# Adjacency propagation: the sum of a block and its mirror is kept in SBUF and multiplied in place

## What was changed

The addition writes to the chunk's place in `s_store` in place of the PSUM bank, after the wait for that place, which `times_a` had. The multiplication reads and writes that place. TensorE waits for `summed` where it waited for `s_ready` before it writes a bank again.

```diff
-            def add_mirror(b, c):
+            def add_mirror(b, parity, c):
...
-                first = col0 // P
-                bank = mirror[:, mirror_bank(c), 0:width]
-                dve.tensor_tensor(bank, bank, w_blocks(m, k, first, KB), ALU.add).then_inc(summed, 1)
...
-                if k == 0:      # moved from times_a to add_mirror, unchanged
...
                     if u >= DOUBLED:
                         if due(count := (b - 1) * NB + UNIT_DONE[I, J]):
                             dve.wait_ge(back_used, count)
                     elif u == 0:
                         if due(count := (b - 1) * NB):
                             dve.wait_ge(back_used, count)
+                first, at = col0 // P, S_AT[parity, I, J, k]
+                dve.tensor_tensor(s_store[:, at:at + width], mirror[:, mirror_bank(c), 0:width], w_blocks(m, k, first, KB),
+                                  ALU.add).then_inc(summed, 1)
...
                 at, a0 = S_AT[parity, I, J, k], A_AT[I, J, k]
-                dve.scalar_tensor_tensor(out=s_store[:, at:at + width], in0=mirror[:, mirror_bank(c), 0:width],
-                                         scalar=1.0, in1=a_store[:, a0:a0 + width], op0=ALU.mult, op1=ALU.mult,
+                chunk = s_store[:, at:at + width]
+                dve.scalar_tensor_tensor(out=chunk, in0=chunk, scalar=1.0, in1=a_store[:, a0:a0 + width], op0=ALU.mult, op1=ALU.mult,
                                          accum_out=row_sums[:, KB * I + k, J:J + 1]).then_inc(s_ready, 1)
...
                 elif what == "chunk":
                     if due(count := (b - step_before) * NC + n + 1):
-                        pe.wait_ge(s_ready, count)
+                        pe.wait_ge(summed, count)
...
                 if has(q, -2):
-                    pe.wait_ge(s_ready, (q + 2) * NC + ring_before("y", bank)[1] + 1)
+                    pe.wait_ge(summed, (q + 2) * NC + ring_before("y", bank)[1] + 1)
```

More of the change, by code:

```diff
@@ L605, in _ @@
             dve.wait_ge(scale_landed, 16)
-            def add_mirror(b, c):
-                _, I, J, k, col0, width = CHUNKS[c]
+            def add_mirror(b, parity, c):
+                u, I, J, k, col0, width = CHUNKS[c]
                 m = LOAD_OF[I, J]
@@ L632, in times_a @@
                             dve.wait_ge(back_used, count)
+                first, at = col0 // P, S_AT[parity, I, J, k]
+                dve.tensor_tensor(s_store[:, at:at + width], mirror[:, mirror_bank(c), 0:width], w_blocks(m, k, first, KB),
+                                  ALU.add).then_inc(summed, 1)
+            def times_a(b, parity, c):
+                _, I, J, k, _, width = CHUNKS[c]
+                dve.wait_ge(summed, b * NC + c + 1)
+                if isinstance(b, int) and b == 0:
+                    dve.wait_ge(a_ready, c + 1)
                 at, a0 = S_AT[parity, I, J, k], A_AT[I, J, k]
-                dve.scalar_tensor_tensor(out=s_store[:, at:at + width], in0=mirror[:, mirror_bank(c), 0:width],
-                                         scalar=1.0, in1=a_store[:, a0:a0 + width], op0=ALU.mult, op1=ALU.mult,
+                chunk = s_store[:, at:at + width]
+                dve.scalar_tensor_tensor(out=chunk, in0=chunk, scalar=1.0, in1=a_store[:, a0:a0 + width], op0=ALU.mult, op1=ALU.mult,
                                          accum_out=row_sums[:, KB * I + k, J:J + 1]).then_inc(s_ready, 1)
@@ L731, in step @@
                 if has(b, 0):
-                    add_mirror(b, 0)
+                    add_mirror(b, parity, 0)
                 for c in range(NC):
@@ L735, in step @@
                         if c + 1 < NC:
-                            add_mirror(b, c + 1)
+                            add_mirror(b, parity, c + 1)
                         times_a(b, parity, c)
```

## The program it belongs to

```python
def _L0_gnn_ref(x, W, U, w_scale):          # x: 8 x 2048 x 64, W: 8 x 2048 x 2048, float32
    Ws = 0.5 * (W + jnp.swapaxes(W, -1, -2))
    A = jax.nn.sigmoid(U @ U.T)             # U: 2048 x 16
    K = Ws * A[None, :, :]
    deg = jnp.maximum(K.sum(axis=-1), EPS)
    d = jax.lax.rsqrt(deg)
    K = K * d[:, :, None] * d[:, None, :]
    return w_scale * jnp.einsum('bnm,bmc->bnc', K, x)

x = _layernorm(x + _L0_gnn_ref(x, adj, L0_gnn_U, L0_gnn_w_scale), axis=-1)
```

## Baseline

| | |
|---|---|
| median of 3 runs | 630.5 us (626.35 to 630.71) |
| profiled execution: own time, span | 630.27 us, 628.5 us |
| TensorE matmuls busy | 597.7 us (95%) |
| VectorE, GpSimd, ScalarE busy | 417.7, 329.4, 189.0 us |
| granted TensorE clock 0:80, then each 78 us | 0.62, 1.00, 1.00, 0.98, 1.00, 1.00, 1.00 |
| GpSimd busy, 158 to 548 us in stretches of 78 us | 49.95, 45.44, 52.08, 48.48, 48.68 us |
| stretch 236:314: TensorE, VectorE, GpSimd busy | 74.01, 56.59, 45.44 us |
| same stretch: multiplies of L634, all widths (without their accumulator reads) | 21.0 + 2.2 + 1.7 + 1.1 = 26.0 us |

### Its profile

The page is one execution under the profiler, slowest core; times in us unless marked ns, Lnnn a source line. Parts: engine busy times, 40 slices in busy tenths (PEclk is TensorE's granted clock), DMA queues, the critical chain, the costliest instruction groups (busy, mean ns, idle before and its releaser), DMA issues.

```text
span 628.5 us, 11868 instructions
## 1 busy us (share of the span) xinstructions
PE 597.7 (95%) x3558; PEld 322.2 (51%) x3558; DVE 417.7 (66%) x1103; ACT 189.0 (30%) x379; POOL 329.4 (52%) x296
## 2 busy tenths in 40 slices
PE   5999989999999999997999999997999999999993
PEld 4444445555555554654555564654556555545441
DVE  4666668675877488774877488674987488753122
ACT  4423322223222332222222332222222422224432
POOL 0455326552696458760696458761695368653100
PEclk9555599999999999998999999999999999999998
DMA  8788677974898859974899768976798679810100
GB/s 261 231 264 291 200 267 250 311 265 162 268 291 309 251 181 283 344 234 140 263 287 319 240 199 269 339 229 187 256 307 289 209 238 279 319 36 0 34 18 17
DMA packets 104972, 143.53 MB, mean 228 GB/s; under 512 B 39376, under 2 KB 39376, under 8 KB 104912
## 3 DMA queue, kind: packets, MB, share of 16 engines
q1 hardware_dynamic: 88208, 138.56, 67.7%
q10 hardware_dynamic: 16704, 4.20, 3.0%
HBM read 138.54 MB, written 4.19 MB: 227 GB/s over the span
## 4 chain that ended last, share of the span: by engine, by line
PE 86%; DMA 6%; DVE 4%; issue 3%; ACT 1%; SPq 0%; DVEq 0%
PE y L981 29%; PE mirror L926 24%; PE turned L968 16%; PE y L986 8%; DMA w_ring<-in_adj_dram 6%; PE mirror L960 2%; PE y L903 1%; PE mirror L937 1%; PE y L901 1%; PE turned L903 1%; DVE s_store L634 1%; DVE mirror L616 1%; PE turned L901 1%; PE mirror L950 1%; DMA res<-in_L_gnn_U_dram 1%
## 5 line engine op out<-in xcount | busy, mean ns | idle before, releaser
L572 POOL TENSOR_TENSOR colacc<-colacc,s_store 128x512 f32<-128x512 f32 (+3 forms) x221 | 235.5, 1066 | 101.1 <-DVE s_store L634 89.2
L616 DVE TENSOR_TENSOR mirror<-mirror,w_ring 128x512 f32<-128x512 f32 (+1 forms) x320 | 196.7, 616 | 99.1 <-PE mirror L926 91.0
L811 ACT ACTIVATE back<-turned 128x512 f32<-128x512 f32 (+3 forms) x288 | 144.5, 525 | 356.4 <-PE turned L968 355.6
L981 PE MATMUL y<-s_store,x_scaled 128*64 128x512 f32 (+3 forms) x640 | 219.1, 553 | 0.0
L926 PEld LDWEIGHTS mirror<-ident,w_ring 128*128 128x128 f32 x1088 | 126.1, 150 | 142.9 <-issue 73.7
L986 PE MATMUL y<-back,x_scaled 128*64 128x512 f32 (+3 forms) x576 | 199.3, 535 | 0.0
L926 PE MATMUL mirror<-ident,w_ring 128*128 128x128 f32 x1088 | 183.8, 301 | 12.6 <-issue 5.9
L634 DVE SCALAR_TENSOR_TENSOR s_store<-mirror,a_store 128x512 f32<-128x512 f32 (+1 forms) x320 | 191.6, 601 | 0.7 <-ACT a_store L781 0.7
L968 PE MATMUL turned<-ident,s_store 128*128 128x128 f32 x960 | 141.6, 276 | 0.5 <-issue 0.5
L968 PEld LDWEIGHTS turned<-ident,s_store 128*128 128x128 f32 x960 | 109.5, 141 | 34.5 <-ACT back L811 18.8
L563 POOL TENSOR_TENSOR colacc<-s_store 128x512 f32<-128x512 f32 (+1 forms) x32 | 36.4, 1138 | 123.3 <-DVE s_store L634 123.3
(11 more groups left out here) (70 smaller groups left out, 202.1 us busy)
## 6 DMA issues: line engine op xcount, KB each, us to landing
w_ring<-in_adj_dram SPq DMA_DIRECT2D x256, 512.0 KB, 6.1
x_in<-in_x_dram SPq DMA_DIRECT2D x8, 512.0 KB, 5.4
out_dram<-res ACTq DMA_DIRECT2D x7, 512.0 KB, 7.5
out_dram<-w_ring ACTq DMA_DIRECT2D x4, 128.0 KB, 2.1
res<-in_L_gnn_U_dram SPq DMA_DIRECT2D x1, 128.0 KB, 4.0
w_col<-in_L_gnn_w_scale_dram ACTq DMA_DIRECT2D x1, 0.5 KB, 3.1
```

Of the source, the lines that this page charges most:

```text
L572: pool.tensor_tensor(acc, acc, chunk, ALU.add).then_inc(cols_added, 1)
L616: dve.tensor_tensor(bank, bank, w_blocks(m, k, first, KB), ALU.add).then_inc(summed, 1)
L811: act.activation(back[:, n % BACK_SLOTS, 0:P * blocks], turned[:, n % BACK_BANKS, 0:P * blocks], ACT.Copy).then_inc(back_ready, 1)
L981: pe.matmul(y[lane(J), J % 2, P * block0:SB], x_scaled[:, KB * I + k, :], s_store[:, at:at + SB - P * block0], start=first[J] == (g, "natu ...
```

## Expected

TensorE was taken to bind the kernel before. With the change, GpSimd 49 plus multiplies 26.0 made 75 us, with VectorE's idle time 84, with imperfect turns 87 against 78; 60 us over 7 periods gave 690 us, range 628 to 735.

## Timing with the edit

New time over old: 1.0584, so slower.

The kernel became slower: 663.26 us as the median of 4 runs (661.62 to 667.62) against 628.42 us (621.78 to 630.71, 4 runs), a ratio of 1.0584 with a 95% interval of 1.0482 to 1.0685. The profiled execution took 661.62 us, its span is 659.8 us.

The account below looks back on a forecast made before the run.

Parts of the forecast that it names:

- What bounds the kernel: Between first and last batch: TensorE binds, its matmuls covering 74.0 us of one batch period taken as 78 us.
- The class of the multiply: The multiply reading two SBUF tiles was inferred to shut out, and be shut out by, GpSimd reading SBUF.
- a 16-column instruction: Sign of exclusion: neg_mean, SBUF to SBUF, takes 1043 ns; d_half, same operation and size with GpSimd idle, 175 ns.
- the length and the work of a period: Middle batches: GpSimd, multiplies, VectorE's idle time and imperfect turns add to 87 us against 78, 60 us over 7 periods.
- VectorE's end waits: End of each batch: VectorE idles 5.3 and 3.8 us for the degrees, with GpSimd idle too, raising 75 to 84 us.
- imperfect turns: Each batch period: an estimated 3 us for imperfect turns between GpSimd and the multiplies, raising 84 to 87 us.
- The first batch: Start of the kernel: the first batch loads at its DMA's pace and keeps its length.
- The early return of the bank: TensorE's waits for the multiply to give a PSUM bank back: at most 4.5 us gained in the whole run.
- the two engines do not exclude each other: Strongest rival: no exclusion, the multiply stays at 0.68 us and the bank waits go, 626 us.
- a multiply with two float32 SBUF inputs runs at half rate: Second rival, on the multiply: half rate adds 18 us per period, some 800 us; chance one in ten.

## Afterwards

### Why the direction of the prediction was right and its size too large

The main cause of the measured 5.8% is that the multiply, which now reads two SBUF tiles, and GpSimd's additions, which read SBUF, hold each other up: whichever starts later waits for the other. With only the multiply's first operand moved from PSUM to SBUF in the kernel before, and every wait as it was, the kernel took 671.4 us; with the changed kernel's multiply put back on the PSUM bank it took 627.7 us, as the kernel before did beside it. With GpSimd's additions to the column sums cut to 16 columns, all but the first of each column block, the changed kernel took 614.9 us. In the trace of the changed kernel 202 of 320 multiplies started with over 0.15 us of a GpSimd instruction still to run, and 200 of these were longer, by 137 us in all; in the kernel before 177 started so and none was longer.

**What bounds the kernel.** The prediction held that TensorE binds the steps in the middle. Right: in the 481.5 us between the first and the last degrees of the kernel before it was busy 469.0 us. After the change VectorE is the nearest to full: of a step of 74.2 us it is busy 65.5 us and waits 6.6 us at the end of the batch ((41.6 + 10.9) / 8).

**The class of the multiply.** It held that the new multiply belongs to the instructions that GpSimd can hold, inferred from a 16-column instruction that took 1043 ns where the same one took 175 ns elsewhere. Right: the full multiply went from 680 to 1134 ns on average, and that small instruction fell from 918 to 175 ns once GpSimd's additions were cut. But the small instruction was weak evidence: it reads one SBUF tile, and so did the old multiply, which was never held. That two SBUF inputs put the multiply in this class is shown by the runs that moved its operand, and what puts the small instruction there stays open. The Trainium skill, "SBUF — State Buffer", Who interferes with whom, says that a VectorE instruction with two SBUF inputs contends with a GpSimd instruction that reads SBUF; the runs agree. Behind GpSimd's addition of 1.00 us, which had started 0.10 us earlier, a multiply took 1.31 in place of 0.55 us, and where the multiply was 0.03 us ahead, it took its 0.41 us and the addition grew from 0.73 to 0.96 us. The same page of the Trainium skill, SBUF: two separate sides, says that whichever starts first gets the shared pair of ports for the whole instruction and the other fully blocks. The trace agrees on the order, and on the block but for 0.13 us: a held multiply took its own time and what GpSimd still had to run less that much, in all 200 cases.

**The step that failed: the length and the work of a period.** The prediction added up the work of a batch step of 78 us (GpSimd 49, multiplies 26.0, VectorE's end waits 9.1, imperfect turns 3) and set 87 against 78 over 7 steps, which it gave as 60 us (7 x 9 is 63). The 78 us were a reading error, also in the description of the kernel before: they were only the width of the windows. The instruction that makes the degrees runs at 84.2 us first and at 565.7 us last, 7 steps apart, so a step is 68.8 us. GpSimd's 49 us were those of 78 us; in a step it is busy 289.66 / 7 = 41.4 us. All multiplies before take 191.6 / 8 = 24.0 us a batch, not 26.0. VectorE's waits at the end of a batch are (39.9 + 11.8) / 8 = 6.5 us, not 9.1. So the same sum with the right terms is 41.4 + 24.0 + 6.5 + 3 = 74.9 us against 68.8, 43 us over 7 steps or some 671 us; measured were 74.2 us a step and 38.2 us. The 3 us for imperfect turns was an estimate, and no run isolates it.

That this corrected sum comes so near is in part luck, as two of its parts miss in opposite directions. It lets the 41.4 + 24.0 = 65.4 us of the two engines pass one after the other; in the trace the time in which a multiply or a GpSimd instruction ran was 59.3 us a step (50.5 before the change), about 6 us less; some 5 us of that, an estimate, are the 0.13 us of overlap in each of 200 held multiplies and 86 held additions of GpSimd, over 8 batches. And it leaves 9.5 us in which neither runs; there were 14.9 us of those (18.3 before), about 5 us more. VectorE also has 26 us a step of other work, and part of it runs while GpSimd is idle. So the exclusion was right, but the two engines' times are not by themselves the path that sets the step.

**The first batch.** It was said to keep its length. It ended at 77.4 us and not at 84.2 us, and that took 6.8 us off the loss. The granted clock was at half level (1.2 GHz) in four of the 40 slices of the profile before, and in two slices after, with a third in between. I do not put this down to the change: the kernel before with only GpSimd cut also ended its first batch at 78.7 us, with 0.74 granted in the stretch 0:80, and another execution of the changed kernel, with a mean clock of 0.94 in place of 0.956, had a span of 665.8 in place of 659.8 us. The kernel before itself took 609.2 us in one execution with a mean clock of 0.994, against 630.3 us in the profiled one with 0.951. Why the clock comes back earlier in some executions stays open.

**The early return of the bank.** The change frees the PSUM bank on the addition; that was priced at 4.5 us at most, TensorE's wait for the multiply. With most of GpSimd's reads gone in both, the step was 67.9 us with the change and 69.1 us without, about 8 us over 7 steps, more than that; the medians were 614.9 and 624.7 us. TensorE's waits for loads before the transposes, which the price did not count, were 4.1 us in all with the change and 8.5 us without. In the kernel as it is the gain was covered: TensorE waited 9.7 us for the bank all the same, and 25 us for GpSimd's column sums and for ScalarE's copies to `back`, where it had waited for neither.

**The rivals.** That the two engines do not exclude each other, 626 us, is excluded by the runs above. So is the other, that a multiply with two float32 SBUF inputs runs at half rate, some 800 us, one chance in ten: the 128-column multiply took 281 ns before and after, the 384-column one 547 ns with GpSimd cut, 548 before, and the full ones that started with GpSimd idle after the change 678 ns on average, 680 before. The Trainium skill, "Vector Engine (DVE) Microarchitecture Reference", Points that are easy to get wrong, says that this form, with two SBUF sources that are not bf16, halves throughput; the measurement differs and decides.

### What to carry to other kernels

Before an operand of a VectorE instruction is moved from PSUM to SBUF, look whether GpSimd reads SBUF in the same stretch, and count how many of these instructions would start behind a GpSimd instruction and with how much of it to run: that is what VectorE's time grows by, and it costs the kernel once VectorE's slack is used up. A held instruction has no idle time before it in the profile: it shows as a longer mean for one form, so compare the mean of each form with its shortest. Take the length of a step from an instruction that runs once for each step, not from a window that was cut for convenience.

### What was not expected

- The exclusion did not fall on VectorE alone, and not by width alone. The multiplies of 384 columns took 1290 ns on average and those of 512 columns 1134, while those of 128 columns kept 281 ns. What differs is where they start: 27 of the 32 of 384 columns were held, by GpSimd instructions with 1.01 us to run on average, 154 of the 224 of 512 columns with 0.79 us to run, but only 2 of the 32 of 128 columns.
- VectorE paid 137 us for it in all (328.2 against 191.6 us in multiplies) and GpSimd 38 us, but the kernel only 31 us in the profiled executions, as VectorE had been idle for 18.6 us of a step of 68.8 us; 8.7 us of 74.2 were left idle after the change.
- The addition from PSUM to SBUF took 681 ns and the one that wrote back to its bank 696 ns.
